# Graph attention kernel: every fourth chunk picks four edge columns by matmul instead of five, and VectorE's copies become reductions over one element

## The diff under test

The last of each four chunks now has 4 picks and 12 gathered columns; the others keep 5 and 11. The bank of a pick is now its column `c`, where it was the running count of picks modulo five, and the waits on a bank and on a one-hot column go by the last chunk that used that column. Four copies of VectorE that were written as a maximum of a tensor with itself are now maximum reductions over an innermost dimension of one element.

```diff
-PICKS = (5, 5, 5, 5)
+PICKS = (5, 5, 5, 4)
...
+def used(layer, i, k, c):
+
+    kp = max(x for x in range(k - NB, k) if PICKS[x % NB] > c)
+    return nth(layer, i - (kp < 0), kp % NB, c + 1)
...
             def picks(layer, i, k):
                 for c in range(PICKS[k]):
-                    done = nth(layer, i, k, c + 1)
-                    pick(bank[(AHEAD[k] + c) % RING][:, 0:FB], oh, c, done, done - RING)
+                    pick(bank[c][:, 0:FB], oh, c, nth(layer, i, k, c + 1), used(layer, i, k, c))
...
                 def hots(i, k):
                     for c in range(PICKS[k]):
-                        kp = (k - 1) % NB
-                        same = min(c + 1, PICKS[kp])
-                        one_hot(oh, c, i * NB + (layer * NC + k + 1), nth(layer, i - (k == 0), kp, same))
+                        one_hot(oh, c, i * NB + (layer * NC + k + 1), used(layer, i, k, c))
...
-                        v_.tensor_reduce(view(g[k], c * F, [[1, F]]), view(bank[(AHEAD[k] + c) % RING], 0, [[1, F], [F, TB]]), AX.X, ALU.max)\
+                        v_.tensor_reduce(view(g[k], c * F, [[1, F]]), view(bank[c], 0, [[1, F], [F, TB]]), AX.X, ALU.max)\
...
-                    v_.tensor_tensor(at(RC[b] + 1, [[1, W]]), r_v, r_v, ALU.max).then_inc(E["logit"], 1)
+                    v_.tensor_reduce(at(RC[b] + 1, [[1, W]]), r_v.rearrange("p (j o) -> p j o", o=1), AX.X, ALU.max).then_inc(E["logit"], 1)
...
-                    v_.tensor_tensor(at(XS[b], [[SL, SR]]), at(SO[1 - b] + W, [[SL, SR]]), at(SO[1 - b] + W, [[SL, SR]]), ALU.max).then_inc(E["sc"], 1)
+                    v_.tensor_reduce(at(XS[b], [[SL, SR]]), at(SO[1 - b] + W, [[SL, SR], [1, 1]]), AX.X, ALU.max).then_inc(E["sc"], 1)
...
-                    m_v, s_v = at(MB[b] + 1, [[SL, 2], [1, W]]), at(SO[b] + 1, [[SL, SR], [1, W]])
-                    v_.tensor_tensor(view(o_sb[b], SR, [[1, 2], [OW, W]]), m_v, m_v, ALU.max)
-                    v_.tensor_tensor(view(o_sb[b], 0, [[1, SR], [OW, W]]), s_v, s_v, ALU.max).then_inc(E["ts"], 1)
+                    m_v, s_v = at(MB[b] + 1, [[SL, 2], [1, W], [1, 1]]), at(SO[b] + 1, [[SL, SR], [1, W], [1, 1]])
+                    v_.tensor_reduce(view(o_sb[b], SR, [[1, 2], [OW, W]]), m_v, AX.X, ALU.max)
+                    v_.tensor_reduce(view(o_sb[b], 0, [[1, SR], [OW, W]]), s_v, AX.X, ALU.max).then_inc(E["ts"], 1)
```

More of the change, by code:

```diff
@@ L61 @@
 RING = 5
-assert GROUP % RING == 0 and len(PICKS) == NB
+assert SA == RING and len(PICKS) == NB
 ES = N_EDGES // P
```

## What the kernel has to compute

```python
def _gat(x, edge_index, W, att_s, att_d, bias, heads, ch, neg_slope):
    n = x.shape[0]
    h = (x @ W.T).reshape(n, heads, ch)
    a_s = (h * att_s[None]).sum(-1)
    a_d = (h * att_d[None]).sum(-1)
    src, dst = (edge_index[0], edge_index[1])
    logits = jax.nn.leaky_relu(a_s[src] + a_d[dst], neg_slope)
    m = jax.ops.segment_max(logits, dst, num_segments=n)
    m = jnp.where(jnp.isfinite(m), m, 0.0)
    ex = jnp.exp(logits - m[dst])
    denom = jax.ops.segment_sum(ex, dst, num_segments=n)
    alpha = ex / (denom[dst] + 1e-16)
    out = jax.ops.segment_sum(alpha[:, :, None] * h[src], dst, num_segments=n)
    return out.reshape(n, heads * ch) + bias
...
    h = _gat(x, edge_index, W1, att_s1, att_d1, b1, heads=2, ch=16, neg_slope=0.01)
    ...
    h = _gat(h, edge_index, W2, att_s2, att_d2, b2, heads=2, ch=16, neg_slope=0.2)
    ...
    out = _gat(h, edge_index, W3, att_s3, att_d3, b3, heads=1, ch=32, neg_slope=0.2)
...
    x_cand = jax.ops.segment_max(v, col, num_segments=num_nodes)
```

## Where the time went without the edit

| what | value |
|---|---|
| median time | 15,013.11 us |
| the profiled execution's own time | 14,977.75 us |
| its span | 14,975.9 us |
| TensorE matmuls busy | 12,421.6 us (83%) x55055 |
| VectorE busy | 8,387.2 us (56%) x15554 |
| ScalarE busy | 8,114.9 us (54%) x11412 |
| GpSimd busy | 9,465.1 us (63%) x9608 |
| chain that ended last, by engine | PE 69%, issue 15%, DVE 7% |
| chain that ended last, by line | L932 57%, L929 10% |

### Its profile

The page is one execution under the profiler, slowest core; times in us unless marked ns, Lnnn a source line. Parts: engine busy times, 40 slices in busy tenths (PEclk is TensorE's granted clock), DMA queues, the critical chain, the costliest instruction groups (busy, mean ns, idle before and its releaser), DMA issues.

```text
span 14975.9 us, 206681 instructions
## 1 busy us (share of the span) xinstructions
PE 12421.6 (83%) x55055; PEld 10554.2 (70%) x55055; DVE 8387.2 (56%) x15554; ACT 8114.9 (54%) x11412; POOL 9465.1 (63%) x9608
## 2 busy tenths in 40 slices
PE   3998999985699998999299999999758888988884
PEld 2887878874578787878277877777636666666663
DVE  5555555554455555555255555555536666666665
ACT  3666666663466666666166665566435554555552
POOL 5666666666666666666666666666666555555554
PEclk9999999997899999999599999999879999999997
DMA  2333333332222222222122222222223333333331
GB/s 85 80 84 80 81 80 80 84 80 51 49 48 48 48 49 48 49 49 48 33 48 48 49 48 48 48 48 48 44 75 92 91 89 90 91 89 91 89 91 49
DMA packets 875717, 979.36 MB, mean 65 GB/s; under 512 B 332166, under 2 KB 654132, under 8 KB 875380
## 3 DMA queue, kind: packets, MB, share of 16 engines
q1 hardware_dynamic: 539524, 728.33, 17.7%
q0 software_dynamic: 307888, 198.91, 9.8%
q10 hardware_dynamic: 28224, 51.21, 0.9%
HBM read 624.17 MB, written 353.40 MB: 65 GB/s over the span
## 4 chain that ended last, share of the span: by engine, by line
PE 69%; issue 15%; DVE 7%; another core or an unknown queue 6%; POOL 1%; ACT 1%; DVEq 0%; DMA 0%; ACTq 0%; SPq 0%; POOLq 0%
PE bank L932 57%; PE bank L929 10%; DVE u_sb L1721 1%; POOL nodebuf L759 1%; DVE adf L1685 1%; DVE s_b L1711 1%; DVE xw L1680 1%; PE bank L973 1%; DVE xw L1689 1%; ACT x_nm L1017 0%; DVE pc L1698 0%; PE bank L964 0%; PE xw L964 0%; ACT oh_x L1107 0%
## 5 line engine op out<-in xcount | busy, mean ns | idle before, releaser
L932 PE MATMUL bank<-tab,oh 128*128 128x448 f32 x35280 | 8078.3, 373 | 912.7 <-issue 907.1
L828 POOL DMA_INDIRECT g<-table,idx x6435 | 6452.3, 1003 | 3462.8 <-issue 1789.7
L932 PEld LDWEIGHTS bank<-tab,oh 128*128 128x128 f32 x35280 | 6774.0, 193 | 1828.2 <-issue 1183.4
L1107 ACT ACTIVATE oh<-nodebuf 128x896 fp32r<-128x896 bf16 x2940 | 2672.3, 946 | 3850.5 <-remote 1859.8
L1595 DVE TENSOR_REDUCE g<-bank 128x32 f32<-128x480 f32 x2940 | 1816.7, 649 | 3953.1 <-remote 2798.4
L1100 ACT ACTIVATE nodebuf<-nodebuf,key_at 128x640 bf16<-128x640 f16 (+1 forms) x5488 | 3890.2, 789 | 30.7 <-issue 2.4
L828 POOL DMA_INDIRECT g<-tablex,idx x2341 | 2208.5, 943 | 1519.2 <-issue 667.1
L932 PE MATMUL bank<-tab,oh_x 128*128 128x448 f32 x9408 | 2174.8, 382 | 6.2 <-issue 5.9
L932 PEld LDWEIGHTS bank<-tab,oh_x 128*128 128x128 f32 x9408 | 1876.5, 200 | 201.1 <-issue 10.5
L929 PE MATMUL bank<-tab,oh 128*128 128x480 f32 x5880 | 1830.9, 392 | 207.0 <-issue 164.9
L929 PEld LDWEIGHTS bank<-tab,oh 128*128 128x128 f32 x5880 | 1137.7, 194 | 345.3 <-issue 207.6
(11 more groups left out here) (298 smaller groups left out, 6939.5 us busy)
## 6 DMA issues: line engine op xcount, KB each, us to landing
state<-o_sb SPq DMA_DIRECT2D x585, 288.0 KB
g<-table,idx POOLq DMA_INDIRECT x6435
auxx<-wide SPq DMA_DIRECT2D x97, 1056.0 KB
xd_in<-auxx SPq DMA_DIRECT2D x194, 512.0 KB
nodebuf<-keys_g SPq DMA_DIRECT2D x588, 160.0 KB
nodebuf<-keys_g SPq DMA_DIRECT2D x588, 150.0 KB
xe_t<-in_edge_attr SPq DMA_DIRECT2D x196, 256.0 KB
vmax<-o_sb ACTq DMA_DIRECT2D x194, 256.0 KB
```

The source lines that it names most:

```text
L828: eng.indirect_dma_start(o, None, t[:, :], bass.IndirectOffsetOnAxis(ap=idx[k][:, j:j + 1], axis=0)).then_inc(e_g[k][j // (W // 2)], 16)
L932: last = eng.matmul(o[:, 0:FR], hot[:, b, at], tab[:, a, b * FR:(b + 1) * FR], start=False, stop=(b == LB - 1 and a == 1))
L1107: eng.activation(hot[:, :, at], far[:, :, at], ACT.Relu, scale=-2.0, bias=1.0).then_inc(E["oh"], 1)
```

## Measured

New time over old: 1.0146, so slower.

The changed kernel takes 15,231.25 us (median of 7 runs, 15,207.21 to 15,241.99), beside 15,009.64 us of the kernel before (8 runs). The ratio is 1.0146, with a 95% interval of 1.0134 to 1.0158. The kernel became slower by 1.5%, where 3% less time had been forecast.

The account below looks back on a forecast made before the run. The prediction took TensorE's matmuls in the attention layers as the bound: 425 us for 147 picks removed, plus up to 71 us less standing still, 425 to 496 us saved, giving 14,540 us (14,460 to 14,660).

Parts of the forecast that it names:

- TensorE sets the time: In the three attention layers TensorE is the bound: 16.8 us a chunk, 14.4 us of picks and 2.4 us standing still.
- The extra gather is off the path, GpSimd has 10 us to spare in four chunks: GpSimd's gathers in four chunks grow from 57.2 to 58.5 us, under TensorE's 63.9 us; spare time shrinks from 10 to 5.
- A pick on the path is worth 2.89 us, 147 of them 425 us: On TensorE in the attention layers, one pick fewer in each fourth chunk saves 147 x 2.89 = 425 us.
- The standing still goes with the matmuls, or with the chunks: TensorE's 2.4 us standing still per chunk: by matmuls, 147 x 0.48 = 71 us more is saved; by chunks it stays.
- The copies do not matter: VectorE's copies (largest 1.15 us) become reductions; VectorE is busy 56%, so a cheaper or somewhat dearer form moves nothing.
- The rival that was named: A late bank read or gather around the short chunk holds TensorE 4 us per four chunks: 588 us, about 15,100; slower 0.02.

## Review

### Why the prediction was wrong

The changed kernel took 222 us more (1.46%) because each fourth chunk has one gather more: this gather alone, added to the kernel before, made it 1.42% slower.

- **"TensorE sets the time" was wrong.** The forecast saw no wait between TensorE's picks and took its matmuls for the bound, and its standing still in the middle of a pick as a cost of its own. By the timelines what sets the time is a loop between GpSimd and TensorE: after some 11 gathers that GpSimd issues one after the other, TensorE falls to single matmuls 0.7 or 1.4 us apart, and its finished picks are not seen by the other engines; about 2.0 us after GpSimd stops, all go on; and GpSimd stops only when it has to wait for such a pick. A group of four chunks, with 44 gathers before and 45 after, grew from 67.1 to 69.2 us. With 2 gathers a chunk instead of 11, and nine columns of 16 left out, the kernel took 9.2% less, and TensorE's idle time in the twelve later matmuls of the picks fell from 912.7 to 59.5 us.
- **"The extra gather is off the path, GpSimd has 10 us to spare in four chunks" was the step that failed.** The kernel before with this gather alone, all picks kept, became slower by 1.42% (1.25 to 1.59%), against the change's 1.46% (1.34 to 1.58%). This is the main cause of the loss: 147 gathers at 1.43 us each, 211 us. The spare time was not spare. It was GpSimd's wait for a finished pick, and the timelines show the signal of that pick arriving only after GpSimd had stopped.
- **"A pick on the path is worth 2.89 us, 147 of them 425 us" was wrong.** The duration was read rightly, but the pick was not on the path: the changed kernel without the extra gather took 0.9995 of the time before (0.9986 to 1.0005). One pick fewer with its uneven order gained nothing; a run with one pick fewer in an even order was not made.
- **"The standing still goes with the matmuls, or with the chunks" was wrong.** By the one a fifth of a chunk's standing still would have gone with each pick, by the other none. The idle time in the twelve later matmuls of the picks grew from 912.7 to 1,157.7 us with 5% fewer matmuls.
- **"The copies do not matter" held** as far as it was measured: with the old copies put back, the changed kernel stayed at 1.0128 (1.0111 to 1.0145), and the largest copy takes 1.141 us in the new form and 1.152 us in the old.
- **The rival that was named had the right side and the wrong cause.** It feared a bank wanted after four picks instead of five, or a late gather, that would hold TensorE. It priced this at 588 us; the loss was 222 us. The same order of picks and banks with 11 gathers in every chunk took 0.9995 of the time before. What the extra gather costs is the gather itself, not its lateness after the short chunk: it costs the same with all picks kept.
- **A second idea fell as well**, that TensorE's sequencer runs short of instructions because its loop is long. The Trainium skill, "Runtime: NRT & Kernel Launch", section "Instruction fetch mechanics", says that a taken branch whose target lies outside the window on hand costs a fetch before execution can go on. In this case a loop body of 70 matmuls instead of 280, with a branch four times as often, left the time at 0.9996 (0.9986 to 1.0006), so no such cost is seen on the path here.
- **Why TensorE does not get through while GpSimd issues is open.** The traces show that it is so, and that register operations of SyncE are slowed while GpSimd issues (in 1,200 to 3,000 us a median of 700 ns, up to 1,419; 37 ns always when 9 of 11 gathers are left out), many of them while TensorE is still at full pace. They do not show which part of the chip the engines share. A shortage of DMA bandwidth is not seen: in the standstill of 10 us that was looked at the DMA engines moved 12 GB/s, and 85 GB/s at full pace right behind it. The Trainium skill, "Perfetto Trace Analysis", section "DMA Instruction — SWDGE (GPSIMD)", says that the reported end of such a gather is when its descriptors are made, and that the transfer ends later. The trace agrees: in the kernel before the last packet of a run's gathers ended 1.1 us after the row of the last gather (median of 132 runs), and TensorE was back at full pace 0.8 us after that packet, 2.0 us after the row. Whether the transfers or the making of the descriptors do the harm was not tried.
- **The lower clock is not the cause.** The granted clock in 4,500 to 6,500 us fell from 0.97 to 0.91 with the change, and in the standstill of 10 us that was looked at it fell to 0.50. But the changed kernel without the extra gather had 0.92 and took no more time than before, and the kernel before with the extra gather alone had 0.96 and took 1.42% more.

### What to carry to other kernels

Idle time of an engine in the middle of independent work, with no wait that the profile shows, can be a wait all the same: lay the timelines of all engines over it and look for what stops just before it ends. Before an engine's idle time is counted as room for more work, ask what ended that idle time, and whether it ended only because the engine was idle. Where GpSimd issues indirect gathers back to back beside a dense stream of matmuls, price a gather by a run with one more of them: here it cost 1.43 us each time, where it had been taken to cost nothing, and one pick fewer gained nothing. How evenly the runs of gathers fall did not matter here (0.9995 and 0.9996 of the time with runs of uneven length). Waits that hold GpSimd back can be worth keeping: with each made easier by one chunk the kernel took 9.45% more.

### What was not expected of the hardware

- In a run of gathers at 1.25 us each, TensorE slows after some 11 of them to matmuls 0.7 or 1.4 us apart, and a run of 17 made one pick last 11.5 us instead of 2.9. SyncE's register operations took up to 1,419 ns in runs of gathers, against 37 ns with 2 gathers a chunk.
- Picks that by the trace were done were seen by ScalarE and VectorE only when the standstill ended, both at the same instant. In the changed kernel both went on at 5252.93 us, after waits of 14.70 (ScalarE) and 15.67 us (VectorE); counted from the start, VectorE then read the pick whose matmuls lie at 5234.92 to 5237.97 us, two picks before the slow one. (The ends of matmuls in a trace are modelled, so the delay of about 15 us is good to a microsecond or so.)
- Letting GpSimd go one chunk earlier, with the same gathers and picks, made the kernel 9.45% slower.
- A maximum reduction over one element and a maximum of a tensor with itself take the same time on VectorE: 1.141 and 1.152 us for 544 elements, 207 and 214 ns for 34.
